# First stage reordered: values and logits of all batches behind the first four q/k products, routing spread between them, TensorE warmed

### What does this kernel compute?

```python
xn = (x - mean) / sqrt(var + 1e-5)
# attention: 16 heads, q1, k1, q2, k2 of 8 columns, v of 16, causal
q1, k1, q2, k2, v = split(xn @ Wqkv)
lam = exp(lq1 . lk1) - exp(lq2 . lk2) + LAMBDA_INIT
diff = softmax(q1 k1') v - lam * softmax(q2 k2') v
att = (1 - LAMBDA_INIT) * rmsnorm(diff) @ Wproj
# experts: the 2 largest of 8 gate weights for each token
w = softmax(xn @ Wg + bg);  top two of w
h = gelu(xn @ W1[e] + b1[e]);  h = gelu(h @ W2[e] + b2[e])
ffn = sum over the top two e of w[e] * (h @ W3[e] + b3[e])
return x + att + ffn
```

### What was edited?

- q/k products 0 to 3 come first, then turning, values and logits of all four batches, then products 4 to 15 with the scores of units 0 and 1 between them. All four batches of turned rows are kept, products have more PSUM banks in turn.
- TensorE runs 34 transposes of the identity before the first rows; it waits for the weights, and for the mask halves, only where it needs them, and turns each tile of rows as it comes.
- ScalarE makes the second bfloat16 part (VectorE did) and copies the logits; the bias is added to all at once.
- The routing steps on VectorE stand between the remainders and maxima. The sums over experts take three steps instead of seven. GpSimd makes the slots' places. The table of experts of the tiles (texp) is made behind the unit loop.

Lines taken out are left out below where the listing above shows them.

```diff
@@ -427,9 +435,29 @@
             names = "abcd"[:len(v.shape) - 3]
             return v[:, bass.ds(j, 1)].rearrange(f"p o y {' '.join(names)} -> p (o y) {' '.join(names)}")
-        W_IN = 16 * (3 + 1 + 4 + 2 + 1)
-        CONSTS = 20
-        RT_STEPS = 42
+        W_IN = 16 * 3
+        SMALL_IN = 16 * (1 + 4 + 2 + 1)
+        CONSTS = 23
+        RT_STEPS = 29
+        FIRST = 4
+        QK_BANK = (4, 5, 6, 7, 4, 5, 6, 4, 5, 6, 4, 5, 7, 6, 7, 6)
+        FREED_BY = {n: max(m for m in range(n) if QK_BANK[m] == QK_BANK[n]) for n in range(4, 4 * B)}
+        VG_BANK = (0, 1, 6, 7)
+        max_out0 = bank[6][0:8 * KB, 0:P // 2].bitcast(BF16)
+        def vg_bank(nv):
+            return bank[VG_BANK[nv % 4]]
+        def qk_bank(n):
+            return bank[QK_BANK[n]]
+        def xnT_of(b):
+            if b < 2:
+                return xnT[:, b]
+            return shared[:, (b - 2) * KC * T:(b - 1) * KC * T].rearrange("p (k n) -> p k n", k=KC)
...
+                for c, ready in enumerate((part0, part1, part2)):
+                    sp.wait_ge(ready, n + 1)
+                    to = stack[:, (Q_IN, K_IN)[f % 2][c]]
+                    sp.dma_start(to, parts[:, n % 4, c, :].unsqueeze(1).to_broadcast(list(to.shape))
+                                 ).then_inc(stacked[n % 4], 16)
+            for n in range(FIRST):
+                store(n)
+            for k in range(4):
+                sp.wait_ge(stacked[k], 16 * 3)
+            sp.wait_ge(minus_in, 16 * 2)
+            for u in range(3):
+                load(0, u)
+            for n in range(FIRST, 11):
+                store(n)
             put_max(0, 0)
+            for n in range(11, 4 * B):
+                store(n)
...
@@ -564,6 +596,9 @@
             own.done(pool.memset(minus1[0:2, :], -1.0))
             own.done(pool.memset(no_slot[:, :, 1], 0.0))
             own.done(pool.memset(outT[:, 1, :], 1.0))
+            own.done(pool.memset(a1[:, :, :], 0.0))
+            own.done(pool.memset(sums_of[3], 0.0))
+            own.done(pool.memset(big[:, sums_at:sums_at + 3 * (NE + 5)], 0.0))
             own.wait()
             for m in (ident, identb):
...
-                    n += 1
+            def third_part(n):
+                pool.wait_ge(part1, n + 1)
+                pool.tensor_tensor(parts[:, n % 4, 2, :], rest[:, n % 2, :], parts[:, n % 4, 1, :],
+                                   ALU.subtract).then_inc(part2, 1)
+            for n in range(4 * B):
+                third_part(n)
             pool.wait_ge(v_copied, TT)
             pool.wait_ge(rings_set, 2)
             pool.tensor_copy(v_unit[:, 0, :, :, 0:VW], v_all[:, 0]).then_inc(v_ready, 1)
+            pool.wait_ge(slot_known, 1)
+            at = Steps(pool, slot_step)
+            whole = 1.5 * 2 ** 23
+            at.done(pool.tensor_scalar(slot_lo, slot_f, float(NT + 1), None, ALU.mult))
+            at.then_wait(pool.tensor_scalar(slot_hi, slot_f, 1.0 / P, 0.5 / P - 0.5, ALU.mult, ALU.add))
+            at.then_wait(pool.tensor_scalar(slot_hi, slot_hi, whole, None, ALU.add))
+            at.then_wait(pool.tensor_scalar(slot_hi, slot_hi, whole, 1.0 - P * (NT + 1), ALU.subtract, ALU.mult))
+            at.then_wait(pool.tensor_tensor(slot_lo, slot_lo, slot_hi, ALU.add))
+            pool.tensor_copy(slot_at[:, :], slot_lo).then_inc(slots_ready, 1)
             pool.wait_ge(slots_ready, 1)
             pool.wait_ge(slot_zero, 16)
...
...
+                    act.activation(xnT_of(b)[:, k, :], bank[2 + k][:, :], ACT.Copy).then_inc(xnT_ready, 1)
+            def first_part(n):
+                act.wait_ge(qk_ps, n + 1)
+                if n >= 4:
+                    act.wait_ge(stacked[n % 4], 16 * 3 * (n // 4))
+                act.activation(parts[:, n % 4, 0, :], qk_bank(n), ACT.Copy).then_inc(part0, 1)
+            def second_part(n):
+                act.wait_ge(rest_ready, n + 1)
+                act.activation(parts[:, n % 4, 1, :], rest[:, n % 2, :], ACT.Copy).then_inc(part1, 1)
+            def copy_v(nv):
+                b, k = divmod(nv, KB)
+                act.wait_ge(vg_ps, nv + 1)
+                act.activation(v_all[:, b * HG:(b + 1) * HG, k, :, 0:VD],
+                               vg_bank(nv)[:, 0:D].rearrange("p (g h e) -> p g h e", g=HG, h=4),
+                               ACT.Copy).then_inc(v_copied, 1)
+                act.activation(logits[:, nv, :], vg_bank(nv)[:, D:D + NE], ACT.Copy).then_inc(lg_copied, 1)
             def copy_mT(i, r):
                 act.wait_ge(max_ps, 4 * i + r + 1)
...
+                act.activation(mT[:, r % 2, :], max_out0 if isinstance(i, int) and 4 * i + r == 0 else max_out,
+                               ACT.Copy).then_inc(mT_ready, 1)
+            act.sem_inc(exp_done, 3)
+            deviations(0)
+            copy_xnT(0)
+            deviations(1)
+            first_part(0)
+            first_part(1)
+            second_part(0)
+            first_part(2)
+            deviations(2)
+            second_part(1)
+            first_part(3)
+            copy_xnT(1)
+            second_part(2)
+            act.wait_ge(rings_set, 2)
+            copy_v(0)
+            copy_v(1)
+            second_part(3)
+            copy_v(2)
+            copy_v(3)
+            deviations(3)
+            copy_xnT(2)
+            for nv in range(KB, 2 * KB):
+                copy_v(nv)
+            copy_xnT(3)
+            for nv in range(2 * KB, TT):
+                copy_v(nv)
             act.wait_ge(lam_ready, 1)
             act.activation(lam_e, lam_d, ACT.Exp).then_inc(lam_exp, 1)
...
+            first_part(FIRST)
+            for n in range(FIRST + 1, 4 * B):
+                first_part(n)
+                second_part(n - 1)
+                if n == 9:
+                    act.wait_ge(ex9_in, 1)
+                    act.activation(ex9, ex9, ACT.Exp).then_inc(ex9_out, 1)
+                if n == 12:
+                    copy_mT(0, 0)
+            second_part(4 * B - 1)
...
...
+            def remainder(n):
+                dve.wait_ge(part0, n + 1)
+                if n >= 2:
+                    dve.wait_ge(part2, n - 1)
+                dve.tensor_tensor(rest[:, n % 2, :], qk_bank(n), parts[:, n % 4, 0, :], ALU.subtract
+                                  ).then_inc(rest_ready, 1)
+            norm_all_stats(0)
+            norm_scales(0)
+            norm_all_rows(0)
+            norm_all_stats(1)
+            norm_scales(1)
+            norm_all_rows(1)
+            remainder(0)
+            norm_all_stats(2)
+            remainder(1)
+            norm_scales(2)
+            remainder(2)
+            norm_all_rows(2)
+            remainder(3)
+            norm_all_stats(3)
+            dve.wait_ge(small_in, SMALL_IN)
             st.then_wait(dve.tensor_tensor(lam_pr, lam_in[:, 0:4:2, :], lam_in[:, 1:4:2, :], ALU.mult))
             dve.tensor_reduce(lam_d, lam_pr, X, ALU.add).then_inc(lam_ready, 1)
...
+            norm_scales(3)
+            norm_all_rows(3)
             s = Steps(dve, rt)
...
@@ -995,62 +1045,80 @@
             def over_e(v):
                 return v.unsqueeze(2).to_broadcast([P, TT, NE])
...
             rev = rev8.unsqueeze(1).to_broadcast([P, TT, NE])
...
+            def largest(lg, m):
                 do(dve.tensor_reduce(m, lg, X, ALU.max))
                 do(dve.tensor_tensor(eq, lg, over_e(m), ALU.is_equal))
                 do(dve.tensor_tensor(eq, eq, rev, ALU.mult))
+            def first_of(w, oh):
                 do(dve.tensor_reduce(w, eq, X, ALU.max))
                 do(dve.tensor_tensor(oh, eq, over_e(w), ALU.is_equal))
+            dve.wait_ge(consts, CONSTS)
+            dve.wait_ge(lg_copied, TT)
+            do(dve.tensor_tensor(logits, logits, bgb.unsqueeze(1).to_broadcast([P, TT, NE]), ALU.add))
+            largest(logits, m1)
+            remainder(4)
+            first_of(wm, oh1)
+            do(dve.scalar_tensor_tensor(out=lg2, in0=oh1, scalar=NEG, in1=logits, op0=ALU.mult, op1=ALU.add))
+            maxima(0, 0, 0)
+            remainder(5)
+            maxima(0, 0, 1)
+            largest(lg2, m2)
+            remainder(6)
+            maxima(0, 0, 2)
+            first_of(wm2, oh2)
             dve.tensor_tensor(oh12, oh1, oh2, ALU.add).then_inc(oh_ready, 1)
+            remainder(7)
+            maxima(0, 0, 3)
             do(dve.tensor_tensor(ex9[:, :, 0:NE], logits, over_e(m1), ALU.subtract))
             dve.tensor_tensor(ex9[:, :, NE:9], m2.unsqueeze(2), m1.unsqueeze(2), ALU.subtract
                               ).then_inc(ex9_in, 1)
+            remainder(8)
+            maxima(0, 0, 4)
             dve.wait_ge(lam_exp, 1)
             do(dve.tensor_tensor(neglam[:, :], lam_e[:, 1:2], lam_e[:, 0:1], ALU.subtract))
             do(dve.tensor_scalar(neglam[:, :], neglam[:, :], -LAMBDA_INIT, None, ALU.add))
+            remainder(9)
+            maxima(0, 0, 5)
             dve.wait_ge(rank_ps, 2)
             do(dve.tensor_copy(cnt, bank[7][:, TT * NE:(TT + 1) * NE]))
```

(170 more changed lines are left out.)

53 lines of the change are left out of this document (12 added, 41 removed).

### Where does the old version spend its time?

How to read it: one execution, slowest core, us unless ns; L and a number is a source line. 1 busy time by engine, 2 the same in 40 slices (tenths; PEclk the granted TensorE clock), 3 DMA queues, 4 the chain that set the end, 5 groups by cost and what they waited for, 6 DMA issues and landing times.

```text
span 658.4 us, 17458 instructions
## 1 busy us (share of the span) xinstructions
PE 594.6 (90%) x5531; PEld 426.2 (65%) x5532; DVE 397.8 (60%) x660; ACT 338.5 (51%) x858; POOL 320.8 (49%) x469
## 2 busy tenths in 40 slices
PE   0899569999999999999787999999999999999991
PEld 0455324444444444444356999999999999999980
DVE  4675878999999999999854234433333344333320
ACT  1333248888888888888632333343333333433330
POOL 5233126767777677766661154433443444334321
PEclk9999959999999999999899999999999999999996
DMA  6569733232342424233558112221122222211214
GB/s 202 167 217 295 245 110 99 82 97 92 110 113 65 115 85 130 81 97 101 190 181 277 25 32 40 40 40 32 32 38 34 32 40 40 40 32 32 31 18 143
DMA packets 56902, 63.73 MB, mean 97 GB/s; under 512 B 8376, under 2 KB 49032, under 8 KB 56720
## 3 DMA queue, kind: packets, MB, share of 16 engines
q1 hardware_dynamic: 44832, 50.53, 24.7%
q0 software_dynamic: 8704, 10.39, 9.7%
q10 hardware_dynamic: 3344, 2.54, 1.2%
HBM read 40.87 MB, written 24.32 MB: 99 GB/s over the span
## 4 chain that ended last, share of the span: by engine, by line
PE 67%; DVE 15%; DMA 6%; issue 4%; ACT 2%; SPq 2%; POOL 2%; DVEq 1%; POOLq 0%; ACTq 0%
PE pair L1404 31%; DVE mx L937 10%; PE bank L1426 10%; PE bank L1288 8%; PE bank L1276 4%; PE pair L1225 4%; PE bank L1245 3%; PE pair L1231 2%; PE bank L1297 2%; ACT shared L807 1%; PE bank L1397 1%; DMA slot_rows<-pair_now,at_now 1%; DMA k_stack<-big 1%; DMA sums<-d_all,token_i 1%; DMA behind<-behind 1%
## 5 line engine op out<-in xcount | busy, mean ns | idle before, releaser
L937 DVE TENSOR_REDUCE mx<-pair 128x4 f32<-128x512 f32 (+2 forms) x192 | 191.8, 1041 | 12.1 <-PE pair L1231 10.0
L807 ACT ACTIVATE shared<-bank 128x512 f32<-128x512 f32 (+2 forms) x384 | 180.6, 522 | 34.8 <-PE bank L1276 30.3
L866 ACT ACTIVATE d_all<-pair,b12T 128x128 f32<-128x128 f32 x312 | 89.3, 368 | 159.2 <-PE pair L1404 159.2
L712 POOL DMA_INDIRECT sums<-d_all,token_i x39 | 62.5, 1602 | 157.1 <-DVE d_all L1161 97.0
L667 POOL TENSOR_SCALAR_AFFINE_SELECT shared<-shared 128x512 f32<-128x512 f32 x128 | 82.1, 642 | 59.5 <-ACT shared L807 52.4
L1161 DVE SCALAR_TENSOR_TENSOR d_all<-vbuf,slot_sb,d_all 128x256 f32<-128x256 f32 x39 | 18.9, 485 | 120.1 <-ACT d_all L873 120.1
L1288 PE MATMUL bank<-shared,vbuf 128*32 128x512 f32 (+3 forms) x1024 | 89.9, 445 | 1.4 <-POOL shared L667 1.3
L1426 PE MATMUL bank<-shared,d_all 128*128 x312 | 73.7, 380 | 1.4 <-ACT d_all L866 1.4
L1404 PE MATMUL pair<-d_all,x_all 128*128 128x128 f32 x640 | 74.7, 275 | 0.0
L1225 PE MATMUL pair<-big 48*128 48x384 bf16 (+3 forms) x512 | 68.6, 306 | 6.2 <-DVE mx L937 2.1
L1404 PEld LDWEIGHTS pair<-d_all,x_all 128*128 128x128 f32 x640 | 73.1, 192 | 0.1
(11 more groups left out here) (164 smaller groups left out, 732.1 us busy)
## 6 DMA issues: line engine op xcount, KB each, us to landing
big<-in_L_ffn_W SPq DMA_DIRECT2D x20, 512.0 KB, 3.8
big<-q_stack SPq DMA_DIRECT2D x64, 96.0 KB, 2.3
big<-k_stack SPq DMA_DIRECT2D x64, 96.0 KB, 2.4
shared<-in_L_ffn_W SPq DMA_DIRECT2D x8, 512.0 KB, 5.2
q_stack<-big SPq DMA_DIRECT2D x8, 384.0 KB, 3.3
k_stack<-big SPq DMA_DIRECT2D x8, 384.0 KB, 3.3
x_all<-in_L_attn_x SPq DMA_DIRECT2D x4, 512.0 KB, 9.5
q_stack<-big SPq DMA_DIRECT2D x8, 256.0 KB, 3.3
```

The costliest lines, as they stand in the source:

```text
L712: pool.indirect_dma_start(out=sums, out_offset=bass.IndirectOffsetOnAxis(ap=token_i[:, j:j + 1], axis=0), in_=ybuf[:, j % 2, :], in_offset ...
L807: act.activation(pt[kb][:, 2 * h + c0:2 * h + c0 + heads, :], src, ACT.Exp, scale=SCALE).then_inc(exp_done, 1)
L866: ins = act.activation(hT[layer][:, q, c, :], bank[2 * layer + q][:, c * P:(c + 1) * P], ACT.Gelu, bias=b12T[:, bass.ds((layer * NE + e) * ...
L937: dve.tensor_reduce(top[:, :, c0:c0 + heads, t], src, X, ALU.max).then_inc(s_read, 1)
```

### How fast was the old version?

| | |
|---|---|
| median of 3 | 661.22 us (660.89 to 661.64) |
| the profiled execution | 660.19 us, span 658.4 us |
| PE busy | 594.6 us, 90% of the span |
| DVE busy | 397.8 us, 60% |
| ACT busy | 338.5 us, 51% |
| POOL busy | 320.8 us, 49% |

### What did the forecast say?

The first stage, up to the loop's first exponential, was taken to set the gain: 17 us earlier, plus 2 us from full clock, less 2.5 us for the write and table steps; forecast 645 us, range 638 to 652.

### What happened to the run time?

The kernel now needs 1.6% less time.

The changed kernel takes 649.96 us (median of four, 648.13 to 650.51) against 661.43 us beside it: a ratio of 0.9841, 95% interval 0.9816 to 0.9865. By the medians it is faster by 11.5 us where 16 were forecast; by the ratio it is 10.5 us. The quotient of the two medians is 0.9827, inside the interval of the ratio. 649.96 lies inside the range of 638 to 652.

What follows compares the result with a forecast made beforehand.

Steps and rivals of the forecast that it cites:

- the routing alone on VectorE: Before the loop: TensorE does nothing from 76 to 80 us; spreading routing between remainders and maxima keeps TensorE fed.
- the 75 to 76 forecast: End of the first stage: the first exponential comes near 75 to 76 us, 17 us earlier.
- this write: Loop start: 2 MB of normalized rows ahead of the second unit's maxima in the DMA queue; 2.5 us lost with table steps.
- the moved table steps: Behind the loop: three steps of the expert table move there; 2.5 us lost together with the 2 MB write.
- what the stage gives: First stage, start to first exponential: ends 17 us earlier, and the kernel should lose what the stage loses.
- the full clock: Around the first exponential: granted clock, 0.50 until about 96 us before, becomes full and gives back 2 us.
- point of reference: Kernel before: the unit loop's first exponential taken at 92.97 us, from which the 17 us gain is counted.
- sum of the stage: First stage: warming ends near 14 us, first turning and q/k 8 us, last logit 42 to 43 us, then 32 us.
- slower case: Last twelve stores take 4.3 us each instead of 2.7, stage ends at 94 us, time 663 us; slower 0.03.

### Why was the prediction right, and where it was not?

- **The main cause of the gain is the earlier and shorter first stage, and not the hiding of the routing.** The routing is the 12.6 us of small VectorE steps that choose each token's experts. With all of it put back behind the last maxima, in one piece, the changed kernel still took 652.67 us, 0.9846 of the kernel before against 0.9841 for the change. So 10.2 of 10.5 us are there without the spreading (9.6 of 11.5 us by the medians). In the profile of that kernel the routing starts 5.4 us earlier than before (71.8 against 77.1 us) and takes 10.0 us instead of 12.6, as its sums take fewer steps, GpSimd makes the places and the table of experts is made behind the loop; the first unit's result comes 8.2 us earlier (91.58 against 99.75). The earlier start comes in part from the warming and the later waits: these alone, in the kernel before, took 656.22 us against 661.56, 0.9915, or 5.6 us, and without the warming transposes the changed kernel took 655.83 us, 4.0 us more than with them (5.0 by the medians). The order of the products, the additional banks and ScalarE's share of the split were not tried by themselves.

- **The forecast saw the routing alone on VectorE, with TensorE idle, as the chief cost removed. That failed as an account of this gain.** Spreading it did remove that stretch, and the first exponential came at 73.8 us, even before the 75 to 76 forecast. But a 2 MB write of the normalized rows is issued at 77.6 us before and 78.1 us after. Before, it ran beside the routing, where the profile shows nobody waiting for it; now it stands at the start of the loop. TensorE was busy for 2.86 of 8 us from 80 to 88 us, waiting 5.1 us of them for 4 KB of maxima that took 5.33 us to land. With the write issued at 37 us instead, the same 8 us had 6.76 busy and the kernel took 646.13 us, 5.7 us less (4.7 by the medians). With the write early and the routing in one piece behind everything it took 651.96 us. So the spreading is worth 6.3 us with the write out of the way, and with it there 0.3 us by the ratios or 1.9 by the medians, both within the uncertainty.

- **Two terms of the sum were mis-sized, and they share the miss of 5.0 us (645 against 649.96).** The first is this write. The forecast named it and set 2.5 us for it together with the moved table steps; moving the write away gave 4.7 us by the medians and 5.7 by the ratios, 2.2 to 3.2 us more. The second is what the stage gives: the forecast had 17 us, and 2 us more from the full clock. With the write out of the way the kernel is 16.2 us faster than before, 2.8 us less than these 19. The write was sized as a delay of one small transfer. The whole group behind it is delayed: with the maxima sent ahead of the write, the first unit's result came 7.0 us earlier, and then TensorE waited 6.4 us for the load of a later unit behind the same write; the time was 650.74 us. By the Trainium skill, page DMA: Bandwidth & Descriptors, section Queues, rings and completion order, each DMA engine takes the descriptors of one issuing engine's queue in ring order. The trace agrees in that 4 KB issued behind the write took 5.33 us to land, and 1.83 us earlier in the same stage, with no write ahead. They landed at 86.6 us, a microsecond before the last of the write (87.6), so the delay is not a wait for all of it.

- **A point of reference was wrong.** The forecast read a chain piece at 92.97 us as the loop's first exponential and took 17 us from it. In the kernel before the first exponentials ran at 83.1 us, so that the step from first to first is 9.3 us (83.1 to 73.8) and not 17. The chain lists only what ended last; the first execution of a line must be read from its own rows. What the loop keeps is the shift of the first unit's result, 9.1 us, and 14.9 us (84.87) with the write early. That this comes near the 17 us is in part luck. From first exponential to first result the kernel before took 16.7 us, with the routing and the half clock in this stretch, and the kernel with the early write 11.9 us (from 73.0 us); the forecast counted only 2 us of clock there.

- **The sum of the stage was near.** The first q/k products ended at 21.9 us (forecast about 22), the last logits came at 38.8 us (42 to 43), because the sum counted the value products and the turning as longer than they ran (a turning took 0.87 us and not 1.2), and the rest of the stage took 35 us and not 32. In it one product waited for the PSUM bank with the routing's rank products until VectorE had read them: TensorE was busy for only 0.39 of the 2 us from 58 to 60, the clock fell, and the product took 3.61 us instead of 1.9.

- **The clock was read rightly before, and after it was not full throughout as the forecast had it.** Before, the granted clock is 0.50 (the 1.2 GHz level) from 80 to 96 us; after, it is 0.57 at 76 to 80, 0.50 at 84 to 88 and 0.79 at 56 to 64 us, each time behind or in a gap of TensorE. So the 2 us that the forecast took for the full clock are not separated by any run. At the start the transposes paid: four q/k products took 7.11 us behind them, and without them three took 7.84. The Trainium skill, page TensorE: Matmul & The Clock Gate, Part 1, says that the default state is throttled and activity releases it. The durations agree at the start: the 8 transposes of the first rows took 0.89 us after 6.73 us of warming and 1.98 us without.

- **The slower case did not come about.** The forecast took 342 GB/s as the highest rate of the stores; before, 366 GB/s were moved from 56 to 64 us. The last stores, bunched behind the values, kept pace: the last landed at 79.8 us, where the slower case had the stage end at 94.

### What carries over to other kernels?

When a serial stretch is hidden, look for what ran beside it without cost: here a 2 MB write in the same DMA queue had been free behind the routing, and became a wait worth about 5 us once the routing was gone. Issue such a bulk transfer as early as its data allow, when the queue has room, and do not merely send the first small transfer ahead of it; the next one waits instead. Measure a part of a change by taking it out of the whole and again with the suspected second limit removed, since two waits beside each other make either look worthless.

### What did the runs show of the hardware?

- The warming transposes sped up the q/k products only where work followed closely. In the changed kernel 34 transposes (6.73 us) were followed by rows at once, TensorE had 2.73 us of work between 12 and 16 us, and four q/k products took 7.11 us (the same 7.11 in the kernel with the early write, where the rows came 0.6 us behind the warming). In the kernel before with the same transposes, TensorE had 1.32 us of work between 12 and 16 us, the clock stood at 0.50 from 18 to 20 us, and the products took 8.82 us, as with no warming at all (8.85 us).
- In the kernel before, the window from 16 to 20 us has a granted clock of 1.00 in the records, while its first q/k products take 8.85 us where the next four take 6.88. A granted clock of 1.00 at the start of the trace is thus not proof of a warm engine here; the durations of equal products tell more.
